# Graph attention with a hyperbolic map: weight folded into the preparation, ELU as max(min(e,1), z+1), five chunks of rows instead of six

**Profiler page.** The page is one execution under the profiler, slowest core; times in us unless marked ns, Lnnn a source line. Parts: engine busy times, 40 slices in busy tenths (PEclk is TensorE's granted clock), DMA queues, the critical chain, the costliest instruction groups (busy, mean ns, idle before and its releaser), DMA issues.

```text
span 206.0 us, 2829 instructions
## 1 busy us (share of the span) xinstructions
PE 149.5 (73%) x799; PEld 88.7 (43%) x810; DVE 144.5 (70%) x662; ACT 84.4 (41%) x314; POOL 48.2 (23%) x75
## 2 busy tenths in 40 slices
PE   0668900149999999999999999999995939546200
PEld 0568800025655556544446444436431726435100
DVE  0888999689997530893991975845948596688543
ACT  2235782169200003749104657005594605442340
POOL 2991000018886230142375240000000000000000
PEclk9999965558999999999999999999997596999955
DMA  3999999999999999999999999999999970001800
GB/s 118 292 221 213 213 213 216 213 213 213 216 212 215 212 215 212 215 212 213 215 215 211 213 216 214 212 212 214 215 213 211 216 154 5 0 0 44 340 0 29
DMA packets 11089, 38.07 MB, mean 185 GB/s; under 512 B 1472, under 2 KB 1856, under 8 KB 11072
## 3 DMA queue, kind: packets, MB, share of 16 engines
q0 software_dynamic: 9216, 33.56, 81.4%
q1 hardware_dynamic: 1856, 4.33, 6.0%
HBM read 69.34 MB, written 2.10 MB: 347 GB/s over the span
## 4 chain that ended last, share of the span: by engine, by line
PE 52%; DVE 29%; ACT 6%; DMA 6%; issue 3%; SPq 2%; DVEq 0%; ACTq 0%
PE acc L989 44%; DVE masks L748 7%; DMA xs<-in_x_dram 6%; PE Z L530 4%; DVE masks L614 3%; PE spare L976 3%; DVE y L387 2%; DVE xs L369 2%; DVE z L647 2%; ACT y L505 2%; SPq L269 1%; DVE masks L582 1%; ACT accS L479 1%; DVE E L359 1%; DVE E L383 1%
## 5 line engine op out<-in xcount | busy, mean ns | idle before, releaser
L989 PE MATMUL acc<-masks,split 128*128 128x512 bf16 (+1 forms) x565 | 119.9, 366 | 16.4 <-DVE masks L748 15.8
L989 PEld LDWEIGHTS acc<-masks,split 128*128 128x128 f16 x576 | 57.4, 103 | 70.3 <-DVE masks L748 19.2
L748 DVE TENSOR_SCALAR masks<-raw,w_bf 128x1024 bf16<-128x1024 bf16 (+2 forms) x192 | 63.5, 390 | 9.3 <-PE acc L989 6.2
L544 POOL DMA_DIRECT2D raw<-in_adj_t_dram x64 | 47.0, 758 | 73.9 <-DVE masks L748 66.6
L377 DVE RECIPROCAL s_rden<-Z 128x4 f32<-128x4 f32 (+2 forms) x12 | 2.0, 173 | 20.6 <-PE Z L530 20.5
L472 ACT ACTIVATE E<-y 128x127 f32<-128x127 f32 x46 | 13.6, 297 | 4.8 <-DVE y L387 4.7
L479 ACT ACTIVATE accS<-acc,hmean 128x512 f32<-128x512 f32 (+2 forms) x12 | 5.9, 541 | 22.0 <-PE acc L989 21.9
L484 ACT ACTIVATE E<-Z,s_rden 128x128 f32<-128x128 f32 x32 | 9.0, 378 | 6.4 <-DVE s_rden L377 6.4
L359 DVE SCALAR_TENSOR_TENSOR E<-y 128x127 f32<-128x127 f32 x18 | 4.4, 287 | 10.4 <-ACT y L510 10.3
L589 DVE BATCH_NORM_STATS2 masks<-xs 128x6 f32<-128x128 f32 x32 | 6.6, 280 | 6.7 <-DMA xs<-in_x_dram 6.7
L901 ACT ACTIVATE hmean<-spare 128x1 f32<-128x1 f32 x1 | 0.2, 171 | 26.8 <-PE spare L976 26.8
(11 more groups left out here) (129 smaller groups left out, 134.8 us busy)
## 6 DMA issues: line engine op xcount, KB each, us to landing
raw<-in_adj_t_dram POOLq DMA_DIRECT2D x64, 512.0 KB, 35.4
xs<-in_x_dram SPq DMA_DIRECT2D x4, 512.0 KB, 7.3
out_dram<-xs SPq DMA_DIRECT2D x3, 512.0 KB, 3.6
out_dram<-xs SPq DMA_DIRECT2D x1, 256.0 KB, 4.4
out_dram<-xs SPq DMA_DIRECT2D x2, 128.0 KB, 2.0
wa<-in_w_att_dram SPq DMA_DIRECT2D x1, 64.0 KB, 3.1
masks<-in_w_gcn_dram SPq DMA_DIRECT2D x1, 63.0 KB
masks<-in_a_dram SPq DMA_DIRECT2D x1, 0.5 KB, 3.4
```

The costliest lines, as they stand in the source:

```text
L544: eng.dma_start(raw[:, tile % SLOTS, :], adj_t[tile]).then_inc(raw_in[tile % SLOTS], 16)
L748: ins = eng.tensor_scalar(out=by_block(masks, tile % MASKS, c_i)[:, j, :], in0=by_block(raw, tile % SLOTS, c_i)[:, j, :], scalar1=0.0, sca ...
L989: ins = nc.tensor.matmul(sums[c_i][:, I], part[:, b, :], m[:, I], start=(part is hi and b == 0), stop=(part is lo and b == NB - 1))
```

**Timings so far.**

- median of 3 runs: 208.53 us
- profiled execution, its own time: 207.75 us
- its span in the trace: 206.0 us
- PE / DVE / ACT / POOL busy: 149.5 / 144.5 / 84.4 / 48.2 us
- chain that ended last: PE 52%, DVE 29%, ACT 6%, DMA 6%, issue 3%

**Reference program.**

```python
h = maximum(layernorm(x), 0)                    # x: 4096 x 128, f32
logx = logmap0(h)                               # rows scaled by arccosh and 1/norm
Wx = logx[:, 1:] @ W_gcn                        # 127 x 127
h_in = logmap0(proj(expmap0(concat(0, Wx))))    # each row of Wx times a scalar
h = h_in @ W_att                                # 128 x 128
e = h @ a_att[:128] + (h @ a_att[128:]).T
att = softmax(where(adj > 0, e, -9e15), axis=1) # adj: 4096 x 4096, 0 or 1
emb = proj(elu(att @ h))
out = x + expmap0(sigmoid(logmap0(emb)))
```

**Patch.** The preparation multiplies by W_gcn @ W_att (column 0 replaced as before) in a second set of products, so H already holds `h` and the tail only transposes (`ident` in place of `wa`). The squares for the norm of Wx are all taken by ScalarE, from PSUM. The maximum over partitions is spread by one product and one reduction, and its minimum is checked later, after the second mask. ELU(z) + 1 is max(min(exp(z), 1), z + 1): ScalarE makes z + 1 (VectorE in the last chunk), one VectorE operation a half combines them, and the later steps take the 1 off by a bias. In all chunks but the last, ScalarE also takes all squares of the sigmoid. Chunks are 8, 8, 8, 4, 4, stages and phases are placed anew, and the weights come in one array.

```diff
-CHUNK = [8, 8, 8, 4, 2, 2]
+CHUNK = [8, 8, 8, 4, 4]
...
-    (3, 1): [(2, 0)], (3, 2): [(2, 1)], (3, 3): [(2, 2)], (3, 4): [(2, 3), (2, 4)], (3, 6): [(2, 5)],
-    (3, 7): [(2, 6)],
-    (4, 0): [(2, 7), (3, 0), (3, 1)], (4, 1): [(2, 8), (2, 9), (3, 2)], (4, 2): [(3, 3), (3, 4)],
-    (4, 3): [(3, 5), (4, 0)],
-    (5, 0): [(4, 1), (3, 6)], (5, 1): [(4, 2), (3, 7), (4, 3), (4, 4)], (5, 2): [(3, 8), (3, 9), (4, 5)],
-    (5, 3): [(4, 6), (4, 7), (4, 8), (4, 9)] + [(5, stage) for stage in STAGES]}
...
+WIDE_TAIL = {(0, 4): 0, (0, 7): 1, (0, 9): 2, (0, 10): 3, (0, 11): 4, (0, 15): 5, (1, 0): 6, (1, 1): 7, (1, 2): 8}
+AFTER_TILE = {(c + 1 + later, k): [(c, stage)] for c in range(2) for (later, k), stage in WIDE_TAIL.items()}
...
+    (3, 2): [(2, 0)],
+    (3, 4): [(2, 1)], (3, 5): [(2, 2)], (3, 6): [(2, 3)], (3, 7): [(2, 4)],
+    (4, 1): [(2, 5), (3, 0)], (4, 2): [(2, 6)], (4, 3): [(2, 7), (2, 8), (3, 1)], (4, 4): [(3, 2)],
+    (4, 5): [(3, 3), (3, 4)], (4, 7): [(3, 5), (3, 6), (3, 7), (3, 8)] + [(4, stage) for stage in STAGES],
...
+SCALAR_ORDER = [(c, phase) for c in range(2) for phase in PHASES]
+SCALAR_ORDER += [(2, phase) for phase in range(7)] + [(3, 0), (2, 7), (3, 1), (2, 8)]
+SCALAR_ORDER += [(3, phase) for phase in range(2, 9)] + [(4, phase) for phase in PHASES]
...
+                if not lean:
+                    own("rden1")
+                    for turn, h in enumerate((1, 0)):
+                        if turn:
+                            eng.wait_ge(ta, ab + A["e0"])
+                        for b in halves_of[h]:
+                            ins = eng.tensor_scalar(out=yo[:, b, :], in0=Z_block(n, b), scalar1=s["rden"][:, b:b + 1],
+                                                    scalar2=1.0, op0=ALU.mult, op1=ALU.add)
+                        ins.then_inc(z1_done, 1)
+                    eng.wait_ge(z1_done, 2)
                 for h, blocks in enumerate(halves_of):
                     eng.wait_ge(ta, ab + A[f"e{h}"])
                     B = slice(blocks[0], blocks[-1] + 1)
-                    step(eng.tensor_scalar(out=Eo[:, B, :], in0=Eo[:, B, :], scalar1=1.0, scalar2=-1.0,
-                                           op0=ALU.min, op1=ALU.add))
-                    own(f"em{h}")
-                    for b in blocks:
-                        ins = eng.scalar_tensor_tensor(out=yo[:, b, :], in0=Z_block(n, b), scalar=s["rden"][:, b:b + 1],
-                                                       in1=Eo[:, b, :], op0=ALU.mult, op1=ALU.max)
-                    step(ins, 2 if h == 1 and lean else 1)
...
+                    step(eng.scalar_tensor_tensor(out=yo[:, B, :], in0=Eo[:, B, :], scalar=1.0, in1=yo[:, B, :],
+                                                  op0=ALU.min, op1=ALU.max))
...
                         ins = eng.activation(Eo[:, b, :], Z_block(n, b), ACT.Exp, scale=s["rden"][:, b:b + 1])
+                        if lean:
+                            ins = eng.activation(yo[:, b, :], Z_block(n, b), ACT.Identity,
+                                                 scale=s["rden"][:, b:b + 1], bias=1.0)
...
-                step(square_sums(sigo, "ssq", halves_of[0]))
+                step(square_sums(sigo, "ssq", range(n) if lean else halves_of[0]))
...
-                    last = nc.tensor.matmul(Z_block(n, b), accS[:, (o + b) * P:(o + b + 1) * P], wa[:, :],
-                                            start=(b == blocks[0]), stop=(b == blocks[-1]))
+                    last = nc.tensor.transpose(Z_block(n, b), accS[:, (o + b) * P:(o + b + 1) * P], ident[:, :])
...
-            for u in range(ACT_SQUARES, QN - 2):
-                square_H(u)
...
-            for u in range(QN - 2, QN):
-                square_H(u)
...
-            eng.wait_ge(tmmT_done, 1)
-            eng.tensor_reduce(out=gmm[:, :], in_=misc[0:1, 0:2 * P].rearrange("o (a p) -> o a p", a=2),
-                              axis=AX.X, op=ALU.max).then_inc(gmm_done, 1)
...
+            eng.wait_ge(max_all, 1)
+            step(eng.tensor_reduce(out=shift[:, :], in_=misc[:, 0:P], axis=AX.X, op=ALU.max, negate=True), shift_ready)
...
             for u in range(U):
                 if u + 3 < U:
                     copy_zT(u + 3)
-                copy_H(u)
+                square_H(u)
...
-            for u in range(ACT_SQUARES - 1):
-                square_H(u)
+            for u in range(U - 2):
+                copy_H(u)
             eng.wait_ge(roots_ready, 1)
...
-            square_H(ACT_SQUARES - 1)
+            for u in range(U - 2, U):
+                copy_H(u)
...
+            def folded_product(u):
+
+                if u >= 4:
+                    eng.wait_ge(H_done, u - 3)
+                for b in range(QB):
+                    ins = nc.tensor.matmul(tp_ring[u % 4][:, b * P:(b + 1) * P], zT[:, u * QB + b, :], wga,
+                                           start=True, stop=True)
+                ins.then_inc(hp_done, 1)
...
+            nc.tensor.matmul(misc[:, 0:P], tmm[:, 0:1].to_broadcast([P, P]), ident[:, :], start=False,
+                             stop=True).then_inc(max_all, 1)
...
-                    if k == (1 if c_i < 3 else 0):
+                    if k == 1:
                         tail_tensor(eng, CHUNK[before], OFFSET[before], main[before])
```

More of the change, by code:

```diff
@@ L37 @@
 TILES = sum(COUNT)
-OFFSET = [0, 0, 0, 8, 0, 2]
+OFFSET = [0, 0, 0, 8, 0]
 ROOM = 12
@@ L65 @@
 V = {n: i + 1 for i, n in enumerate(
-    ["rden0", "rden1", "em0", "y0", "em1", "y1", "q1", "lift", "one_q", "re", "quot", "root", "u", "m", "w",
-     "ryn", "f", "ssq", "ns", "re2", "quot2", "root2", "rn", "ren", "hsum", "diff", "F", "col0",
+    ["rden0", "rden1", "y0", "y1", "lift", "one_q", "re", "quot", "root", "u", "m", "w",
+     "ryn", "f", "nf", "half", "ns", "re2", "quot2", "root2", "rn", "ren", "hsum", "diff", "F", "col0",
      "o0", "o1"])}
@@ L71, with build @@
 NV, NA = len(V), len(A)
-STAGES = range(10)
+STAGES = range(9)
 PHASES = range(9)
-WIDE_TAIL = {5: [0], 6: [1], 8: [2], 9: [3], 10: [4], 12: [5], 13: [6], 14: [7], 15: [8, 9]}
-AFTER_TILE = {(c, k): [(c - 1, stage) for stage in stages] for c in (1, 2) for k, stages in WIDE_TAIL.items()}
-AFTER_TILE |= {
-    (3, 1): [(2, 0)], (3, 2): [(2, 1)], (3, 3): [(2, 2)], (3, 4): [(2, 3), (2, 4)], (3, 6): [(2, 5)],
-    (3, 7): [(2, 6)],
-    (4, 0): [(2, 7), (3, 0), (3, 1)], (4, 1): [(2, 8), (2, 9), (3, 2)], (4, 2): [(3, 3), (3, 4)],
-    (4, 3): [(3, 5), (4, 0)],
-    (5, 0): [(4, 1), (3, 6)], (5, 1): [(4, 2), (3, 7), (4, 3), (4, 4)], (5, 2): [(3, 8), (3, 9), (4, 5)],
-    (5, 3): [(4, 6), (4, 7), (4, 8), (4, 9)] + [(5, stage) for stage in STAGES]}
[L89 to L95, removed]
+WIDE_TAIL = {(0, 4): 0, (0, 7): 1, (0, 9): 2, (0, 10): 3, (0, 11): 4, (0, 15): 5, (1, 0): 6, (1, 1): 7, (1, 2): 8}
+AFTER_TILE = {(c + 1 + later, k): [(c, stage)] for c in range(2) for (later, k), stage in WIDE_TAIL.items()}
+for place, stages in {
+    (3, 2): [(2, 0)],
+    (3, 4): [(2, 1)], (3, 5): [(2, 2)], (3, 6): [(2, 3)], (3, 7): [(2, 4)],
+    (4, 1): [(2, 5), (3, 0)], (4, 2): [(2, 6)], (4, 3): [(2, 7), (2, 8), (3, 1)], (4, 4): [(3, 2)],
+    (4, 5): [(3, 3), (3, 4)], (4, 7): [(3, 5), (3, 6), (3, 7), (3, 8)] + [(4, stage) for stage in STAGES],
+}.items():
+    AFTER_TILE[place] = AFTER_TILE.get(place, []) + stages
+SCALAR_ORDER = [(c, phase) for c in range(2) for phase in PHASES]
+SCALAR_ORDER += [(2, phase) for phase in range(7)] + [(3, 0), (2, 7), (3, 1), (2, 8)]
+SCALAR_ORDER += [(3, phase) for phase in range(2, 9)] + [(4, phase) for phase in PHASES]
+def build(nc, x, adj_t, weights, out):
     f32, bf16, f16, i32 = mybir.dt.float32, mybir.dt.bfloat16, mybir.dt.float16, mybir.dt.int32
@@ L120, in by_block @@
             return ring[:, slot, :].rearrange("p (j i) -> p j i", j=PER[c])
-        arena = masks[:, MASKS - 2:MASKS, :].rearrange("p s n -> p (s n)").bitcast(f32)
+        arena = masks[:, MASKS - 3:MASKS, :].rearrange("p s n -> p (s n)").bitcast(f32)
         used = [0]
@@ L130, in build @@
         z = sb("z", [P, NB, D], f32)
-        junk = masks[:, 0:MASKS - 2, :].rearrange("p s n -> p (s n)").bitcast(f32).rearrange("p (b d) -> p b d", d=D)
+        junk = masks[:, 0:MASKS - 4, :].rearrange("p s n -> p (s n)").bitcast(f32).rearrange("p (b d) -> p b d", d=D)
         zT = split[:, :, :, :].rearrange("p a b d -> p (a b d)").bitcast(f32).rearrange("p (b d) -> p b d", d=D)
@@ L140, in build @@
         ident = sb("ident", [P, P], f32)
-        wg = prep(P)
+        w_in = prep(2 * P + 1)
+        wa, wg, a2s = w_in[:, 0:P], w_in[:, P:2 * P], w_in[:, 2 * P:2 * P + 1]
         wgT = prep(P)
-        wa = sb("wa", [P, P], f32)
         waT = prep(P)
-        a2s = prep(1)
+        wga = prep(P)
         v_sb = prep(1)
@@ L148, in build @@
         hmean = sb("hmean", [P, 1], f32)
+        minus_one = sb("minus_one", [P, 1], f32)
+        lift_row = prep(P)[0:1, :]
         stats = prep(NB * 6).rearrange("p (b n) -> p b n", n=6)
@@ L159, in build @@
         tmm = prep(2)
```

(161 more changed lines are left out.)

31 lines of the change are left out of this document (3 added, 28 removed).

**Effect.** Faster: a run takes 5.3% less time than it did.

The changed kernel takes 197.64 us (four runs, 197.06 to 198.33) against 208.72 us; the ratio is 0.947, 95% interval 0.943 to 0.951.

A forecast was written before the change was run, and what follows sets the result against it. Bounds: a VectorE, ScalarE and TensorE chain in preparation, nearly always busy TensorE in the wide chunks, then the narrow end with its lone last tail. Gains of 9 us at the end and 1.5 in preparation gave 198.5 us, range 193 to 205.

The forecast's parts named there:

- The last product ends near 177 instead of 191 us, and the last tail starts some 2 us later because ScalarE is still on the chunk before: Narrow end: last product about 14 us earlier, less some 2 us because ScalarE is still on chunk 3.
- The last tail, four blocks instead of two, is about 3 us longer: End of the kernel: the last chunk's tail, with four blocks and a bigger store, takes about 3 us more.
- One chunk's tail, some twenty small operations, goes: about 4 us: Narrow end: one chunk fewer removes a tail of some twenty small dependent operations, about 4 us.
- About 1.5 us are won in the preparation: Preparation: moved squares (1.63 us) and a shorter maximum detour (about 1 us), less ScalarE's delay, win 1.5 us.
- the delay of the pair of roots: Preparation: ScalarE's 32 squares and copies of H delay the roots about 2 us, returning at least half the squares' gain.
- ELU's per-block pass is replaced; the squares go to ScalarE, which has room: Narrow end: ScalarE passes and one wide VectorE operation replace ELU's 4.9 us pass; wide chunks' tails also move work to ScalarE.
- its way to fail: Narrow end: VectorE stands at ScalarE-heavy stages, chunk 4's masks come no earlier, last tail grows 5 us: about 212 us; slower 0.06.
- 4.3 us less VectorE work for wider masks: Narrow end: chunk 4's masks, 512 wide instead of 256, need 8.9 us of VectorE in place of 13.2.
- The wide chunks stay as they are: Three wide chunks: TensorE is almost never idle, tails only move work to ScalarE, so no change in time.
- 14 less 2 less 3: Narrow end sum: earlier last product 14 us, later tail start 2, longer last tail 3, giving 9 us won.

**Why the prediction was right, and which of its terms were off.**

The forecast was 198.5 us (193 to 205); the time is 197.64 us. The main cause of the gain is that the last eight blocks of rows are taken in two chunks of four instead of chunks of four, two and two, so that one chunk tail is gone from the end. (A chunk's tail is what its sum goes through to become output; chunks are counted from 0; the narrow end is the time from about 138 us on, when the chunks of four and two blocks run.) With the five chunks and their order alone, nothing else changed, the kernel took 199.12 us against 207.85 (8.7 of the 11 us); with six chunks put back into the changed kernel it took 207.58 against 207.85. From about 140 us on the kernel is one chain of tails. Measured from one tail's reciprocal of the denominators, VectorE's first step in it, to the next one's, it has four links before (20.58, 15.45, 16.48, 12.89 us to the end) and three after (20.27, 18.87, 17.23). A link of 16.48 fell away; the two that now hold four blocks instead of two, or stand before such a chunk, grew by 7.76; the first link is 0.31 shorter and begins 0.77 earlier. That is 16.48 - 7.76 + 0.31 + 0.77 = 9.8 us, the difference of the two spans (206.0 and 196.2).

The steps, one by one:

- *The last product ends near 177 instead of 191 us, and the last tail starts some 2 us later because ScalarE is still on the chunk before.* The last product ended at 191.15 us before and at 176.03 after, 15.1 us earlier where 14 were forecast (start us, length us, in the chain before and the timeline after):

```profile
189.21 1.94 PE acc L989 x16
```

```profile
172.40 3.63 PE L970 MATMUL acc<-masks,split 128*128 128x512 bf16 x16 [0.66 <-DVE masks L705]
```

  The last tail's reciprocal followed 1.96 us behind it before and 2.94 after: the later start is 1.0 us, half of what was forecast. The reason given is right: the copy of the last sum, on ScalarE at 177.11, stands behind the squares and roots of chunk 3's tail, as these lines of the changed kernel's chain show (start us, length us):

```profile
173.67 0.64 ACT y L500
174.33 1.28 ACT E L457 x8
...
175.92 0.21 ACT s_ln L506
...
177.00 0.21 ACT s_en L511
```

- *The last tail, four blocks instead of two, is about 3 us longer.* It is 4.3 us longer (17.23 against 12.89). That is the width and not the new ELU: with five chunks alone, and the old ELU, the last tail took 16.96 us.

- *One chunk's tail, some twenty small operations, goes: about 4 us.* Too small. With five chunks and their order alone 8.7 us went.

- *About 1.5 us are won in the preparation.* Too small, and not the whole matter. The first product with a mask comes 4.07 us earlier. The forecast did not count that the last quarter of x is there earlier (its statistics began at 15.09 instead of 16.93 us); the delay of the pair of roots by ScalarE's added work, estimated at 2 us, showed as a wait of VectorE of 2.09 us. But the adjacency arrives at its own rate, one tile of 512 KB each 2.46 us (213 GB/s), and VectorE, ahead of it now, waits for tiles. The waits of VectorE from 123 to 160 us (total us, times, longest), of the kernel before and then of the kernel after:

```profile
DVE masks L748 <- DMA raw<-in_adj_t_dram: 3.1, 4, 1.2
```

```profile
DVE masks L705 <- DMA raw<-in_adj_t_dram: 11.6, 9, 1.6
```

  In the changed kernel VectorE begins the tail of chunk 2 after the mask of the third tile of chunk 3 (and what it still owes to chunk 1). The second tile, for which VectorE waited in both kernels, was masked at 134.92 instead of 136.00 us, 1.08 earlier. So 4.07 us at the first product, 4.40 at the copy of chunk 2's sum (134.27 against 138.67), became 0.77 at chunk 2's reciprocal (139.83 against 140.60). Part of this is the new order and not the stream, since it takes the reciprocal one tile later: with five chunks alone, on the old preparation, it came at 141.68, and against that the gain is 1.85. Five traces of the new preparation, with first products between 40.70 and 42.17 us, all had that reciprocal between 139.28 and 139.83. With dummy work put before the maximum, which made the first product 5.2 us later, the reciprocal moved by 1.53 us and the time by some 2.4.

- *ELU's per-block pass is replaced; the squares go to ScalarE, which has room.* This step failed. ScalarE's room lay beside the chain of tails, and the work given to it stands in that chain. With the old ELU alone put back the kernel took 196.92 us (ratio 0.9467, the same); with the old ELU and half of the sigmoid's squares back on VectorE it took 195.24 us, where the changed kernel took 197.99 on the same chip. So this part of the change costs 2.75 us, most of it through the squares. VectorE, relieved of them, waited for their sums instead: 6.3 us in all from 140 us on, against 1.0 with the squares split. It is a mild form of what the forecast named as its way to fail, VectorE standing at stages where ScalarE has much to do. 1.7 us of the loss show in one link: chunk 2's sigmoid squares hold ScalarE for 2.44 us ahead of the copy of chunk 3's sum in the changed kernel (four of eight, 1.2 us, with the split):

```profile
156.52 2.44 ACT E L457 x16
158.96 0.37 ACT accS L465
```

- *4.3 us less VectorE work for wider masks.* The masks from 138 us on took 15.7 us instead of 19.9, 4.2 less. They were on the path: VectorE takes masks and steps of tails in one program order, so masks stand between the steps of a tail, and the chain that ended last goes through them. These are the masks in it behind chunk 3's reciprocal (start us, length us), before, 11.0 us in all, and then after, 3.3 us:

```profile
163.88 1.56 DVE masks L748 x8
...
168.40 1.56 DVE masks L748 x8
...
171.29 1.67 DVE masks L748 x8
...
176.97 1.65 DVE masks L748 x8
...
179.92 1.45 DVE masks L748 x7
...
184.00 1.66 DVE masks L748 x8
...
187.70 1.46 DVE masks L748 x7
```

```profile
160.62 1.14 DVE masks L705 x4
...
162.42 1.10 DVE masks L705 x4
...
168.62 1.04 DVE masks L705 x4
```

  From chunk 2's reciprocal to the end the chain holds some 14 us of masks before and with six chunks put back, 7 with five chunks alone and 5 after. Of the 16.5 us of the link that is gone, 6.2 are masks (the last four lines of before). Whether the gain comes from the fewer steps or from the fewer masks between them is not separated: no run had wide masks and six tails.

- *The wide chunks stay as they are.* Nearly: the transposes took 1.04 us a chunk where the product with W_att took 1.95, and some of it went back in the first products, 3.58 us for eight and 2.47 for the next eight, where the kernel before had its pace (1.89 for eight) from the second tile on.

In the forecast's own terms the end came out at 15.1 less 1.0 less 4.3, which is 9.8 us and all of the gain in the span, where 14 less 2 less 3 were forecast; the share of the preparation is already in the earlier last product and adds nothing to it. So the path was right and the total in part luck: terms that missed by about 1 us each offset one another. Two errors of mechanism offset too: the preparation seems worth more than its term, and the offload to ScalarE, counted as a gain, was a loss. The first of these is argued, not shown, since no run had the new preparation alone. Five chunks with the old tail and the new preparation had a ratio of 0.9355, five chunks alone 0.958, each against the kernel before on its own chip: the preparation with its transposes then gives some 2% more, of which 1.97 us show at chunk 2's reciprocal (139.71 against 141.68). How the rest arises stays open: the runs of five chunks alone lay between 197.40 and 199.54 us, and its trace, with a span of 195.6 us, stands for the lower end, while the trace with the old tail, 194.3 us, stands for the upper end of its runs. Nor was it tried to place chunk 2's tail ahead of the masks that wait for tiles.

**What to carry to other kernels.**

Where the end of a kernel is a chain of dependent small steps, count links, with what an engine puts between their steps: one chunk fewer was worth 16.5 us less 7.8 us of growth, and 6.2 of the 16.5 us were masks that VectorE had to make between the steps of the tail. Work taken off VectorE, the busier engine, and given to ScalarE cost 2.75 us, since it landed in the same chain. And before counting a gain at the start, look at what runs at its own rate beside it: an input stream that was hidden can eat much of it at the first point where an engine must take a tile before, in program order, it serves the chain. Here 5.2 us at the first product were 1.53 us there.

**What was not expected of the hardware.**

A bias from a tile makes ScalarE's operation longer. The groups of ScalarE in the narrow end, first of the changed kernel, then of the one with the old tail (busy us, mean ns):

```profile
L494 ACT ACTIVATE y<-y,s_nf,s_f 128x128 f32<-128x128 f32 x16 | 6.5, 481 | 2.1 <-DVE s_nf L402 2.1
```

```profile
L481 ACT ACTIVATE y<-y,s_f 128x128 f32<-128x128 f32 x16 | 5.0, 389 | 1.4 <-DVE s_f L394 1.4
```

The same exponential takes 481 ns with a bias tile beside its scale tile and 389 without, 92 ns more; the distance between two of them grew likewise, 3.19 us for eight against 2.44. The Trainium skill, page "ScalarE: Activation LUTs", section "What ACT_TABLE_LOAD costs", gives about 93 ns for each per-partition operand of that kind; the trace agrees. The squares of 128x127 grew more in mean length, from 298 to 429 ns, but from one to the next by the same 0.09 us, 0.38 against 0.29. Sixteen exponentials and sixteen squares with a bias in the narrow end thus pay some 32 x 0.09 = 2.9 us of ScalarE's time, an estimate from these rows. That is ScalarE's time and not the kernel's: with the old ELU, which has none of these biases, the kernel took 196.92 us, the same within the noise.

TensorE's first products with a mask ran below their later pace for longer than before (5.8 us for two tiles before, from 44.77 to 50.57; 6.9 after, from 40.70 to 47.59), though it had worked more in the preparation. The granted clock of these stretches tells why. Before, TensorE was idle from 25.3 to 40.1 us; the clock read 0.50 of full speed, its lower level (1.2 GHz), from 28 us on, and 1.00 (2.4 GHz) from 48.3 us. After, TensorE was busy up to 31 us; the clock still read 0.96 from 33 to 36 us, then 0.50 up to 46.0 us, and 1.00 behind it. Why it rose later after the first product than before was not followed up.
